# Mixture-of-experts blocks in two lists, the first one run beside the routing of the last tokens

**Profiler page.** The page is one execution under the profiler, slowest core; times in us unless marked ns, Lnnn a source line. Parts: engine busy times, 40 slices in busy tenths (PEclk is TensorE's granted clock), DMA queues, the critical chain, the costliest instruction groups (busy, mean ns, idle before and its releaser), DMA issues.

```text
span 529.3 us, 10429 instructions
## 1 busy us (share of the span) xinstructions
PE 443.0 (84%) x2927; PEld 396.8 (75%) x2928; DVE 267.5 (51%) x862; ACT 152.2 (29%) x452; POOL 167.7 (32%) x187
## 2 busy tenths in 40 slices
PE   3257999999999730299999999999999999999980
PEld 1145888878888520289889999999999899989960
DVE  5878889999996553033233333333333333323330
ACT  1107776776687220011111011111111101111010
POOL 2411011343333332114243443334433343333321
PEclk9859999999999965599999999999999999999995
DMA  6609970201211011365576666676566656666215
GB/s 164 169 9 181 351 257 22 41 22 21 42 41 42 21 41 25 112 214 152 155 204 204 203 178 188 195 195 158 158 188 194 198 138 173 188 196 176 52 21 168
DMA packets 58040, 72.19 MB, mean 136 GB/s; under 512 B 25335, under 2 KB 46225, under 8 KB 57841
## 3 DMA queue, kind: packets, MB, share of 16 engines
q1 hardware_dynamic: 49504, 61.64, 38.4%
q0 software_dynamic: 8512, 10.26, 11.0%
HBM read 62.12 MB, written 11.85 MB: 140 GB/s over the span
## 4 chain that ended last, share of the span: by engine, by line
PE 51%; DVE 22%; DMA 14%; issue 6%; POOL 2%; SPq 1%; POOLq 1%; ACT 0%; DVEq 0%
PE bank L639 21%; PE bank L651 20%; DMA xg<-xn_rows,gidx 7%; DMA acc_rows<-ys,sidx 3%; DVE low L779 3%; DMA slot_table<-entry,slots 3%; PE bank L511 2%; PE bank L525 2%; PE bank L625 2%; PE bank L487 2%; DVE xn L713 1%; DMA sinw<-in 1%; DVE bst L702 1%; POOL slot_table L295 1%; DVE qc L747 1%
## 5 line engine op out<-in xcount | busy, mean ns | idle before, releaser
L639 PEld LDWEIGHTS bank<-xgTs,w1b 128*128 128x128 f32 x1248 | 147.5, 194 | 4.2 <-issue 2.3
L639 PE MATMUL bank<-xgTs,w1b 128*128 128x128 f32 x1248 | 147.9, 277 | 1.8 <-issue 1.1
L651 PE MATMUL bank<-w2s,hTs 128*128 x624 | 141.7, 380 | 1.0 <-ACT hTs L454 1.0
L651 PEld LDWEIGHTS bank<-w2s,hTs 128*128 128x128 f32 x624 | 115.5, 190 | 15.7 <-issue 1.4
L454 ACT ACTIVATE hTs<-hbT 128x512 f32<-128x512 f32 x78 | 45.0, 622 | 268.8 <-PE bank L651 237.4
L355 POOL DMA_INDIRECT acc_rows<-ys,sidx x39 | 62.0, 1589 | 134.6 <-DVE gs L1122 134.6
L1107 DVE TENSOR_TENSOR hbT<-bank,b1s 128x512 f32<-128x512 f32 x78 | 53.7, 692 | 71.4 <-PE bank L639 65.5
L1114 DVE TENSOR_TENSOR yb<-bank,b2s 128x256 f32<-128x256 f32 x39 | 16.6, 425 | 107.1 <-PE bank L651 107.1
L402 ACT ACTIVATE probs<-bank,low 128x77 f32<-128x77 f32 x256 | 59.8, 349 | 1.8 <-DVE low L779 1.4
L348 POOL DMA_INDIRECT xg<-xn_rows,gidx x39 | 39.0, 1001 | 31.6 <-POOL gidx L345 30.3
L295 POOL DMA_INDIRECT slot_table<-entry,slots x32 | 32.0, 1001 | 46.1 <-DVE slots L910 35.9
(11 more groups left out here) (131 smaller groups left out, 380.3 us busy)
## 6 DMA issues: line engine op xcount, KB each, us to landing
w1b<-in SPq DMA_DIRECT2D x39, 1024.0 KB, 5.5
w2s<-in SPq DMA_DIRECT2D x8, 1024.0 KB, 12.1
acc_rows<-xall SPq DMA_DIRECT2D x8, 256.0 KB
xn_rows<-xn SPq DMA_DIRECT2D x8, 256.0 KB
xall<-in SPq DMA_DIRECT2D x1, 1536.0 KB, 8.7
b2s<-in SPq DMA_DIRECT2D x1, 1024.0 KB, 11.3
table<-slot_table SPq DMA_DIRECT2D x39, 1.0 KB
xg<-xn_rows,gidx POOLq DMA_INDIRECT x39
```

What stands on the lines that cost most here:

```text
L639: last = mm(hT_banks[j // 4][:, (j % 4) * P:(j % 4 + 1) * P], w1b[:, place, k, j * P:(j + 1) * P], xgTs[:, k, :], start=k == 0, stop=k == ...
L651: last = mm(y_bank[:, 0:D], hTs[:, j, :], w2s[:, bass.ds(KF * e + j, 1), :].rearrange("p a d -> p (a d)"), start=j == 0, stop=j == KF - 1)
```

**Starting point.**

| what | value |
|---|---|
| time, median of 3 | 530.69 us (530.2 to 532.33) |
| profiled execution, its time | 531.17 us |
| profiled execution, its span | 529.3 us |
| TensorE matmuls busy | 443.0 us, 84% of the span |
| VectorE busy | 267.5 us, 51% |
| ScalarE busy | 152.2 us, 29% |
| GpSimd busy | 167.7 us, 32% |
| mean granted TensorE clock | 0.937 of full speed |

**Computes.**

```python
x = x + xattn(layernorm(x), ctx)               # softmax(rope(norm(q)) norm(k)^T) v, output projection
xf = layernorm(x).reshape(T, D)
gate_scores = softmax(xf @ gate_w)
topk_scores, topk_idx = top_k(gate_scores, 2)
topk_scores = topk_scores / sum(topk_scores)
h = gelu(einsum('td,edf->etf', xf, w1) + b1[:, None, :])
y = einsum('etf,efd->etd', h, w2) + b2[:, None, :]
out = x + sum_k topk_scores[k] * y[topk_idx[k]]
```

**Patch.** The step loops of the engines end with the last pair's attention. VectorE makes a first list when the first four pairs are routed: nine blocks, all full, of those tokens (an expert's count over 128, rounded down). These blocks' tables, w1 and gathers follow from it. The projection of the last pair, and the normalization, gate and routing of the last two, are written by hand between the first six blocks, which are unrolled on every engine. A second call makes the list of the other thirty blocks in the sixth. The rows of pairs 4 to 7 in HBM are first filled with x, and their stores count on semaphores of their own. The turned rows of blocks go to another bank of PSUM. The number of blocks and the work in each stay. The diff, cut:

```diff
 LN_EPS, HEAD_EPS = 1e-5, 1e-6
 
+EARLY_PAIRS = 4
+EARLY = 4 * EARLY_PAIRS - (EXPERTS - 1)
+UNROLLED = 6
+
 BLOCK_STEPS = 2
 W1_RING = 3
 
...
-        hT_banks, y_bank, xg_bank = banks[0:2], banks[2], banks[3]
+        hT_banks, y_bank, xg_bank = banks[0:2], banks[2], banks[6]
...
-
-            for t in range(PAIRS):
+            sp.dma_start(xn2_rows[2 * P * EARLY_PAIRS:TOKENS, :],
+                         x.rearrange("b s d -> (b s) d")[2 * P * EARLY_PAIRS:TOKENS, :]).then_inc(s["late_filled"], 16)
+
+            def rows_store(t):
+                kept = "stored" if t < EARLY_PAIRS else "late"
+                if t == EARLY_PAIRS:
+                    sp.wait_ge(s["late_filled"], 16)
                 sp.wait_ge(s["x1_ready"], t + 1)
                 sp.dma_start(
                     acc_rows[0:TOKENS, :].rearrange("(t p) d -> p t d", p=P)[:, 2 * t:2 * t + 2, :],
-                    xall[:, 2 * t:2 * t + 2, :]).then_inc(s["acc_stored"], 16)
+                    xall[:, 2 * t:2 * t + 2, :]).then_inc(s["acc_" + kept], 16)
                 sp.wait_ge(s["xn2_ready"], 2 * t + 2)
                 sp.dma_start(
                     xn2_rows[0:TOKENS, :].rearrange("(t p) d -> p t d", p=P)[:, 2 * t:2 * t + 2, :],
-                    xn2[:]).then_inc(s["xn2_stored"], 16)
+                    xn2[:]).then_inc(s["xn2_" + kept], 16)
...
+            def next_loads(n, place):
+                table_load(n + W1_RING)
+                sp.wait_ge(s["hT_done"], 2 * n + 2)
+                settled(sp)
+                w1_load(n + W1_RING, place)
+
+            for t in range(EARLY_PAIRS + 1):
+                rows_store(t)
             sp.wait_ge(s["meta_ready"], 1)
-            w1_load(0, 0)
+            for n in range(W1_RING):
+                w1_load(n, n)
+            sp.wait_ge(s["scattered"], 64 * EARLY_PAIRS)
+            for n in range(W1_RING):
+                table_load(n)
+            rows_store(PAIRS - 3)
+            rows_store(PAIRS - 2)
+            next_loads(0, 0)
+            rows_store(PAIRS - 1)
+            for n in range(1, UNROLLED):
+                next_loads(n, n % W1_RING)
+            sp.wait_ge(s["meta_ready"], 2)
             sp.wait_ge(s["scattered"], 64 * PAIRS)
-            table_load(0)
-            table_load(1)
-            sp.wait_ge(s["gathered"], 16)
-            w1_load(1, 1)
-            for n in range(2, W1_RING):
-                table_load(n)
-                w1_load(n, n)
-
-            with sp.Fori(0, BLOCKS // W1_RING - 1) as m:
+            with sp.Fori(UNROLLED // W1_RING, BLOCKS // W1_RING - 1) as m:
                 for place in range(W1_RING):
-                    n = W1_RING * m + place
-                    table_load(n + W1_RING)
-                    sp.wait_ge(s["hT_done"], 2 * n + 2)
-                    settled(sp)
-                    w1_load(n + W1_RING, place)
+                    next_loads(W1_RING * m + place, place)
...
-            for i in range(-3, PAIRS + 2):
+            for i in range(-3, PAIRS):
...
+            def turn_of_rows(n):
                 pool.wait_ge(s["xgT_done"], n)
                 gather(n)
-            with pool.Fori(0, BLOCKS - 3) as n:
-                pool.wait_ge(s["xgT_done"], n + 3)
-                gather(n + 3)
+
+            def back(n):
                 pool.wait_ge(s["y_ready"], n + 1)
                 add_back(n)
+
+            pool.wait_ge(s["xn2_stored"], 16 + 16 * EARLY_PAIRS)
+            pool.wait_ge(s["acc_stored"], 16 + 16 * EARLY_PAIRS)
+            gather(0)
+            turn_of_rows(1)
+            root_of_x1(PAIRS - 1)
+            turn_of_rows(2)
+            turn_of_rows(3)
+            back(0)
+            turn_of_rows(4)
+            back(1)
+            scatter(PAIRS - 2, 0)
+            turn_of_rows(5)
+            scatter(PAIRS - 2, 1)
+            back(2)
+            turn_of_rows(6)
+            back(3)
+            turn_of_rows(7)
+            back(4)
+            scatter(PAIRS - 1, 0)
+            turn_of_rows(8)
+            scatter(PAIRS - 1, 1)
+            back(5)
+            pool.wait_ge(s["xn2_late"], 16 * (PAIRS - EARLY_PAIRS))
+            pool.wait_ge(s["acc_late"], 16 * (PAIRS - EARLY_PAIRS))
+            with pool.Fori(UNROLLED, BLOCKS - 3) as n:
+                turn_of_rows(n + 3)
+                back(n)
...
+                if i < PAIRS - 1:
+                    at(rows2_turned, i - 1)
...
             gelu(0)
-            with act.Fori(1, BLOCKS) as n:
+            rows2_turned(PAIRS - 2)
+            for n in range(1, UNROLLED):
+                act.wait_ge(s["y_done"], n)
+                gelu(n)
+                if n == 1:
+                    gate_exp(PAIRS - 2)
+                if n == 2:
+                    rows2_turned(PAIRS - 1)
+                if n == 3:
+                    gate_exp(PAIRS - 1)
+            with act.Fori(UNROLLED, BLOCKS) as n:
...
+                if r in (EARLY_PAIRS - 1, PAIRS - 1):
+                    mm(count_bank(), upper[:, 1, :], cum[:, 2, :], start=True, stop=True)
...
-            for i in range(-2, PAIRS + 3):
+            for i in range(-2, PAIRS):
...
+            pe.wait_ge(s["meta_ready"], 1)
+            pe.wait_ge(s["w2_in"], 16 * EXPERTS)
+            xg_turn(0)
+            up_next(0)
+            output_project(PAIRS - 1)
+            pe.wait_ge(s["xgTs_ready"], 1)
+            xg_turn(1)
+            up_next(1)
+            rows2_turn(PAIRS - 2)
+            xg_turn(2)
+            down(0, expert_of(0))
+            gate(PAIRS - 2)
+            up_next(2)
+            xg_turn(3)
+            down(1, expert_of(1))
+            ranks(PAIRS - 2)
+            rows2_turn(PAIRS - 1)
+            up_next(3)
+            gate(PAIRS - 1)
+            xg_turn(4)
+            down(2, expert_of(2))
+            up_next(4)
+            ranks(PAIRS - 1)
+            xg_turn(5)
+            down(3, expert_of(3))
+            for n in range(4, UNROLLED):
+                e = expert_of(n)
+                up_next(n + 1)
+                xg_turn(n + 2)
+                down(n, e)
+            pe.wait_ge(s["meta_ready"], 2)
+            with pe.Fori(UNROLLED // W1_RING, BLOCKS // W1_RING - 1) as m:
...
+            def block_list(first, number, later):
+
+                m.sync()
+                m(v.tensor_scalar(nblki[:, 1, :], nblki[:, 0, :], P.bit_length() - 1, None, ALU.arith_shift_right))
+                m.sync()
+                if later:
+                    m(v.tensor_tensor(nblk, nblki[:, 1, :], taken[:], ALU.subtract))
+                else:
+                    m(v.tensor_copy(nblk, nblki[:, 1, :]))
+                m(v.memset(metaf[:, 2, :], 1.0))
+                m.sync()
+                m(v.tensor_tensor_scan(ends, metaf[:, 2, 0:EXPERTS], nblk, 0.0, ALU.mult, ALU.add))
+                m.sync()
+                m(v.tensor_tensor(begins, ends, nblk, ALU.subtract))
+                wide = [1, number, EXPERTS - 1]
+                ids = blockid[:, 0:number]
+                g, gp = ge[:, 0:number, :], gep[:, 0:number, :]
+                m(v.tensor_tensor(g, ids.unsqueeze(2).to_broadcast(wide),
+                                  ends[:, 0:EXPERTS - 1].unsqueeze(1).to_broadcast(wide), ALU.is_ge))
+                m.sync()
+                if later:
+                    m(v.tensor_tensor(offs, taken[:], begins, ALU.subtract))
+                else:
+                    m(v.tensor_scalar(offs, begins, -1.0, None, ALU.mult))
+                    m(v.tensor_scalar(taken[:], begins, -1.0, float(EARLY), ALU.mult, ALU.add))
+                m(v.tensor_reduce(metaf[:, 0, 0:number], g, AX.X, ALU.add))
+                m.sync()
+                m(v.scalar_tensor_tensor(out=places, in0=offs, scalar=float(P), in1=expert[0:1, 1, :],
+                                         op0=ALU.mult, op1=ALU.add))
+                if not later:
+                    m(v.scalar_tensor_tensor(out=taken[:], in0=taken[:], scalar=0.0, in1=nblk,
+                                             op0=ALU.max, op1=ALU.min))
+                m(v.tensor_copy(meta[:, 0, first:first + number], metaf[:, 0, 0:number]))
+                m.sync()
+                m(v.tensor_tensor(rises[:, 0:EXPERTS - 1], places[:, 1:EXPERTS], places[:, 0:EXPERTS - 1],
+                                  ALU.subtract))
+                m(v.tensor_scalar(metaf[:, 2, 0:number], ids, float(P), places[:, 0:1], ALU.mult, ALU.add))
+                m.sync()
+                m(v.tensor_tensor(gp, g, rises[:, 0:EXPERTS - 1].unsqueeze(1).to_broadcast(wide), ALU.mult))
+                m.sync()
+                m(v.tensor_reduce(metaf[:, 1, 0:number], gp, AX.X, ALU.add))
+                m.sync()
+                v.tensor_tensor(meta[:, 1, first:first + number], metaf[:, 1, 0:number], metaf[:, 2, 0:number],
+                                ALU.add).then_inc(s["meta_ready"], 1)
...
             def rows2(t):
-                dve.wait_ge(s["xn2_stored"], 16 * t + 16)
+                if t <= EARLY_PAIRS:
```

(95 more changed lines are left out.)

**Predicted.** It took latency to bound the kernel where the change acts, TensorE afterwards. A 35 us earlier start plus 2 for full clock, minus 5 for moved work and 7 for stalls, gave 25 us gained: 506 us, 80% between 495 and 517.

**Outcome.** New time over old: 0.9878, so faster.

The kernel after takes 524.6 us (median of 4, 522.62 to 527.27) beside 530.89 us of the kernel before on the same chip: ratio 0.9878, 95% interval 0.9838 to 0.9918, or 6.3 us gained where 25 were forecast. The profiled execution took 523.79 us, its span 522.0 us (529.3 before).

The account below looks back on a forecast made before the run.

Parts of the forecast that it names:

- Direction, and what bounds the stretch: Last attention to first block: bound by a latency chain with TensorE mostly idle; faster by over 0.5% with chance 0.92.
- The first block at about 187 us: Start of the blocks: about 187 us, not 184, for the first list and tables queued behind w1; 35 us earlier.
- Some 2 us back from a start at full clock: First block's multiplications on TensorE: starting at full clock instead of half gives some 2 us back.
- About 5 us of projection, gates and ranks between the blocks: Between the first blocks: projection, gate and ranks moved there cost about 5 us.
- About 7 us of stalls: In the blocks: VectorE's routing and list delay biases TensorE awaits, and gathers queue behind scatters; some 7 us lost.
- The chain hidden behind six blocks, with three more ready behind them: After the last attention: six blocks, 44 us, cover a chain about as long; three more ready blocks follow.
- The other side: First six blocks: each stalls TensorE by 6 us, list and loads hold 8, not 3; 540 us; slower, chance 0.05.

**Why the prediction was right in its direction and wrong in its size.**

The main cause of the small gain: the last pairs' routing, put between the blocks, reaches the second list late and holds the blocks up, since each of its steps waits its turn on an in-order engine, and small DMA transfers wait behind bulk loads and scatters: from the last attention to the tenth block's gathered rows it took 98 us, where the chain before took 40.8. The first block started 28.75 us earlier than before, but at the tenth block, the first that needs the late pairs, 4.30 us were left. That a good part of this is order and not work is shown by a kernel with the same work in another order (one w1 load and not three ahead of the first tables, gathers ahead of scatters, the last pair's routing and the second list one block earlier): it was 20.27 us ahead at the tenth block and took 0.958 of the kernel before, where the change took 0.988. Of these 16 us more, 11.2 are its earlier start and 4.7 less time between the first and the tenth block; with the new start alone, 10.7 us sooner, only 1.5 us more were left at the tenth block, so the start pays only where the list comes earlier too.

Point by point:

- *Direction, and what bounds the stretch* (one latency chain from the last attention to the first block): right. The hole before the first block shrank from 42.2 to 12.8 us.
- *The first block at about 187 us*: it came at 193.74, though the first list inside the pipeline cost only 0.64 us. The mechanism was named, tables of 1 KB behind three 1 MB loads, but sized too small: the issues of three tables spread over 15.46 us, a store of pair 5's rows waited behind them, and VectorE 11.69 us for that store. And scatters, counted only among the stalls, stood ahead of the first gather: pair 4's took 9.52 us to land, and pair 5's, issued behind them, kept GpSimd until 185.23 us. With the first tables behind one w1 load only, and the first gather ahead of those scatters, the first block came at 183.04 us, yet the time was 0.980 of that before: most of the gain was given back by the third block, since the next small transfers now stood behind the other w1 loads. So this term, 6 us of the miss, doesn't explain it by itself.
- *Some 2 us back from a start at full clock*: wrong. After TensorE's wait of 9.68 us for the first gather its granted clock was 0.56 of full over 190 to 200 us, so near the lower of its two levels, 1.2 GHz, and the first 32 multiplications took 6.21 us, as before (5.94).
- *About 5 us of projection, gates and ranks between the blocks*: about right; their multiplications there are busy 6 us.
- *About 7 us of stalls*: here the prediction failed. From block 0 to block 9 the change takes 91.5 us, the kernel before 67.1: 24.4 more, so some 18 of waits and half clock. The steps: the sixth block lost 5.9 us (the last pair's ranks waited 3.58 us for VectorE, and at a granted clock of 0.72 the next 16 multiplications took 5.07 us and not 3.62), the tenth 7.6 (its gather came 4.92 us late, and at a clock of 0.57 those 16 took 5.86 us), the second and third 5.7 together, part of it the moved work. The 20.7 us of waits for gathers that the prediction leaned on were for 18.74 us the one wait before the first block, so they said little of waits between blocks.
- *The chain hidden behind six blocks, with three more ready behind them*: this was the reasoning behind the small stalls, and it was wrong. It took the chain at its old length, 40.8 us from the last attention to the gather, and cut into pieces between blocks it took 98. Of the 57 us more, 55 passed before the last pair's slots stood, in the part that VectorE works through between the blocks, and only 2.5 in the scatters, table and gather behind them. VectorE read the last pair's logits 8 us after they were there, and the ranks some 11 us after. Nine blocks at 7.25 us cover 65 us; on TensorE less, as the turn of the tenth block's rows stands ahead of the eighth's second multiplication in the program. Moving the last pair's routing and the second list up alone brought 0.9%.
- *The other side*, a kernel 9 us slower because each of six blocks is stalled by 6 us: half true in size (18 us in all, and not 36), and too little to make the kernel slower.

In sum, where 25 us were forecast, 28.75 - 6 - 18 left some 4 us at the tenth block, and 6.96 at the last.

The Trainium skill, in "DMA: Bandwidth & Descriptors", section "Issuing engines are not separate DMA queues", says that DMAs started by the sync and the gpsimd engine run on the same 16 DMA engines and interleave. The traces agree: in a kernel that issues three w1 loads and two stores of 256 KB on SyncE just ahead of it, the first gather, issued by GpSimd, took 11.84 us, and 2.81 in the kernel before.

What stays open: how much of the 18 us is order on the engines and how much DMA traffic. The fastest order tried still takes 86.8 us from the first to the tenth block, with a wait of 6.64 us for a gather behind two w1 loads, and the least that any order took is 83.9. Smaller w1 loads in that stretch weren't tried.

**What to carry to other kernels.**

A chain of short dependent steps that is cut up and put between blocks of bulk work doesn't keep its length: count how many turns on each in-order engine it has to wait for, and give it that many blocks of cover, not the sum of its durations. Ahead of a first small transfer that everything waits for, issue only the bulk load that the next step needs, and look what the loads put off will then hold up. Where one of several waits in a row is removed and the time stays, look for the next one before dropping the idea: three reorderings here (tables ahead of w1, the second list earlier, gathers ahead of scatters) brought -0.2% of the time when their effects alone are added, and -2.7% together.

**What the runs showed of the hardware that was not expected.**

- Four scatters of 128 entries of 8 bytes took 8.47 us from the last issue to landing with no w1 load under way, and 11.62 on the same chip with three (9.52 on another chip); the two lots at the end of the kernel before took 5.83 and 7.67. They are not cheap for their 4 KB.
- A burst of 1 MB loads holds up what is issued behind it, on the other queue too. SyncE issues a table of 1 KB and then waits for it: its next issue came 2.6 us later with neither scatters nor loads ahead, 7.0 us beside four scatters and 15.4 beside scatters and three loads, all on one chip (on others 5.5 and 7.9 beside scatters and one load, 12.6 beside scatters and three). With three loads and two stores of 256 KB issued ahead, and the DMA engines moving up to 400 GB/s, a gather of 128 KB took 11.84 us and not 2.81. The Trainium skill, in "DMA: Bandwidth & Descriptors", section "Queues, rings and completion order", says that each DMA engine takes turns between its queues, packet by packet. If the turns were of equal length, the gather would take about twice its own time (an estimate from the 2.81 us, some 6 us); the measured 11.84 is twice that, and it decides.
